# Normalising the softmax numerators on one engine, and the low part of the second half of P^T one step later

**Profile.** How to read it: one execution, slowest core, us unless ns; L and a number is a source line. 1 busy time by engine, 2 the same in 40 slices (tenths; PEclk the granted TensorE clock), 3 DMA queues, 4 the chain that set the end, 5 groups by cost and what they waited for, 6 DMA issues and landing times.

```text
span 188.8 us, 2664 instructions
## 1 busy us (share of the span) xinstructions
PE 168.4 (89%) x967; PEld 136.5 (72%) x967; DVE 129.7 (69%) x217; ACT 114.8 (61%) x210; POOL 49.0 (26%) x73
## 2 busy tenths in 40 slices
PE   7887894897999998999999998999999996785894
PEld 7756673676878787788887787788787774664694
DVE  1224487886697787876798788665988867867512
ACT  3031655677867875659767756587867755565610
POOL 1015030230440053302432052304430303203020
PEclk9997899999999999999999999999999999999999
DMA  4503000030000010000001010000001010000111
GB/s 135 171 0 115 0 0 0 0 110 3 5 0 0 0 54 5 0 0 3 0 0 56 0 56 5 0 0 2 3 2 56 0 56 3 0 0 0 56 59 56
DMA packets 2829, 4.76 MB, mean 25 GB/s; under 512 B 448, under 2 KB 1280, under 8 KB 2816
## 3 DMA queue, kind: packets, MB, share of 16 engines
q1 hardware_dynamic: 2304, 4.39, 6.6%
q10 hardware_dynamic: 512, 0.20, 0.6%
HBM read 2.49 MB, written 2.10 MB: 24 GB/s over the span
## 4 chain that ended last, share of the span: by engine, by line
DVE 29%; ACT 28%; PE 23%; issue 13%; POOL 4%; DMA 2%; ACTq 0%; POOLq 0%
ACT P L515 13%; DVE negmax L669 13%; DVE PT_lo L684 9%; ACT P L539 7%; ACT PT_hi L523 6%; POOL shift L808 4%; PE numer L336 3%; PE aux L343 2%; PE turned L317 2%; PE ring L223 2%; DMA pg_w<-pg_weights_dram 2%; DVE V_lo L656 2%; PE ring L229 2%; PE ring L225 2%; PE ring L224 2%
## 5 line engine op out<-in xcount | busy, mean ns | idle before, releaser
L684 DVE TENSOR_TENSOR PT_lo<-turned,PT_hi 128x512 fp32r<-128x512 f32 x62 | 42.4, 685 | 31.7 <-ACT PT_hi L523 31.7
L515 ACT ACTIVATE P<-ring,shift 128x1024 f32<-128x1024 f32 x32 | 35.7, 1116 | 24.0 <-POOL shift L808 23.9
L523 ACT ACTIVATE PT_hi<-turned 128x512 fp32r<-128x512 f32 x62 | 36.0, 591 | 17.7 <-PE turned L317 17.7
L317 PE MATMUL turned<-identity,P 128*128 128x128 f32 x256 | 38.6, 274 | 6.0 <-DVE P L677 5.5
L317 PEld LDWEIGHTS turned<-identity,P 128*128 128x128 f32 x256 | 31.0, 140 | 15.5 <-DVE P L677 7.6
L669 DVE TENSOR_REDUCE negmax<-ring 128x1 f32<-128x1024 f32 x32 | 38.9, 1217 | 4.4 <-PE ring L225 4.4
L808 POOL TENSOR_SCALAR shift<-negmax,rho 128x1 f32<-128x1 f32 x32 | 11.7, 365 | 113.6 <-DVE negmax L669 110.6
L223 PE MATMUL ring<-Z_hi,t_hi 128*128 128x512 f32 x64 | 27.8, 434 | 2.3 <-DVE t_lo L714 1.5
L677 DVE TENSOR_SCALAR P<-P,rden 128x512 f32<-128x512 f32 x32 | 27.7, 864 | 1.1
L225 PE MATMUL ring<-Z_lo,t_hi 128*128 128x512 f32 x64 | 25.6, 399 | 0.0
L224 PE MATMUL ring<-Z_hi,t_lo 128*128 128x512 f32 x64 | 25.3, 395 | 0.0
(11 more groups left out here) (114 smaller groups left out, 207.6 us busy)
## 6 DMA issues: line engine op xcount, KB each, us to landing
out_dram<-result SPq DMA_DIRECT2D x7, 256.0 KB, 2.0
X<-x_dram SPq DMA_DIRECT2D x3, 512.0 KB, 3.3
X<-x_dram SPq DMA_DIRECT2D x2, 256.0 KB, 4.0
out_dram<-result SPq DMA_DIRECT2D x1, 192.0 KB, 2.0
w<-weights_dram SPq DMA_DIRECT2D x1, 128.0 KB, 5.3
wi<-inner_dram ACTq DMA_DIRECT2D x1, 64.2 KB, 5.6
pg_w<-pg_weights_dram ACTq DMA_DIRECT2D x1, 64.0 KB, 3.5
pg_b<-pg_bias_dram ACTq DMA_DIRECT2D x1, 64.0 KB, 5.1
```

The source lines that it names most:

```text
L317: mm = nc.tensor.transpose(turned[:, j * TILE:(j + 1) * TILE], P[:, n % P_BUFFERS, j * TILE:(j + 1) * TILE], identity[:, :])
L515: nc.scalar.activation(P[:, n % P_BUFFERS, :], ring[:, n % 2, :], ACT.Exp, bias=shift[:, t:t + 1], accum_out=den[:, t:t + 1]).then_inc(pro ...
L523: nc.scalar.activation(PT_hi[:, group % GROUPS, half_chunks(half), k * TILE:(k + 1) * TILE], turned[:, columns(half)].rearrange("p (j r) - ...
L684: nc.vector.tensor_tensor(PT_lo[:, group % GROUPS, half_chunks(half), rows], turned[:, columns(half)].rearrange("p (j r) -> p j r", j=CHUN ...
```

**Timings so far.**

| | before |
|---|---|
| median of three runs | 190.7 us (190.29 to 191.82) |
| the profiled execution's own time | 190.62 us |
| its span in the profile | 188.8 us |
| TensorE busy | 168.4 us (89%) |
| VectorE busy | 129.7 us (69%) |
| ScalarE busy | 114.8 us (61%) |
| GpSimd busy | 49.0 us (26%) |
| chain that ended last | VectorE 29%, ScalarE 28%, TensorE 23%, issue 13% |
| row maximum (L669), one | 1217 ns |
| `PT_lo` (L684), one | 685 ns; 31.7 us of VectorE's idle time stands before it |

**Computes.**

```python
# first block, per image: gives x for the second one
pairwise_weight = jnp.matmul(theta_x, phi_x) / N
y = jnp.matmul(pairwise_weight, g_x)
out = x_flat + _conv1x1(y, out_w, out_b)

# second block
theta = conv1x1(x, theta_w, theta_b).reshape(n, c, hw)
phi = conv1x1(x, phi_w, phi_b).reshape(n, c, hw)
scores = jnp.einsum('ncp,ncq->npq', theta, phi) / jnp.sqrt(c)
attn = jax.nn.softmax(scores, axis=-1)
f = jnp.einsum('npq,ncq->ncp', attn, x.reshape(n, c, hw)).reshape(n, c, h, w)
result = conv1x1(f, conv1_w, conv1_b)
return x + result
```

**Modification.** VectorE normalises all 1024 columns of P in one operation, with one semaphore for both halves; ScalarE's operation for the second half is gone. The subtraction for the second half of tile n moves from the end of VectorE's step n to step n+1, behind the row maximum there and ahead of the first half of tile n+1; the last one stands behind the loop.

```diff
@@ turn, on TensorE
-                pe.wait_ge(probs_normed[half], n + 1)
+                if half == 0:
+                    pe.wait_ge(probs_normed, n + 1)
@@ ScalarE
-            def norm_half(n):
-                t = n % TILES
-                act.wait_ge(rden_ready, n + 1)
-                nc.scalar.activation(P[:, n % P_BUFFERS, columns(1)], P[:, n % P_BUFFERS, columns(1)], ACT.Copy,
-                                     scale=rden[:, t:t + 1]).then_inc(probs_normed[1], 1)
-
...
-            norm_half(0)
             exps(1)
...
                 if n + 2 < ALL:
                     exps(n + 2)
-                norm_half(n + 1)
                 high_turned(n, 1)
@@ norm, on VectorE
-                nc.vector.tensor_scalar(P[:, n % P_BUFFERS, columns(0)], P[:, n % P_BUFFERS, columns(0)],
-                                        rden[:, t:t + 1], None, ALU.mult).then_inc(probs_normed[0], 1)
+                nc.vector.tensor_scalar(P[:, n % P_BUFFERS, :], P[:, n % P_BUFFERS, :],
+                                        rden[:, t:t + 1], None, ALU.mult).then_inc(probs_normed, 1)
@@ VectorE's loop
                 if n + 2 < ALL:
                     row_max(n + 2)
+                if n >= 1:
+                    low_turned(n - 1, 1)
                 low_turned(n, 0)
                 if b + 1 < IMAGES:
                     job_one(b + 1, t)
                 norm(n + 1)
-                low_turned(n, 1)
                 if b + 1 < IMAGES:
                     job_two(b + 1, t)
+            low_turned(ALL - 2, 1)
```

More of the change, by code:

```diff
@@ L152, in build @@
         probs_ready, rden_ready = sem("probs_ready"), sem("rden_ready")
-        probs_normed = [sem(f"probs_normed{h}") for h in range(HALVES)]
+        probs_normed = sem("probs_normed")
         turned_ready, turned_hi, turned_lo = sem("turned_ready"), sem("turned_hi"), sem("turned_lo")
```

**Predicted.** The prediction took a closed 4.79 us loop to bound steps with few jobs, and TensorE those with jobs. Terms of -6, -2, -1 and +0.4 us made about minus 8 us: 182.5 us, range 178 to 189.

**Effect.** The kernel now needs 4.1% less time.

The changed kernel took 183.07 us (median; 182.15 to 183.74), against 190.52 us for the kernel before in the same series. The ratio is 0.9592, with a 95% interval of 0.9522 to 0.9662: 4.1% faster. The profiled execution's span fell from 188.8 to 181.9 us.

What follows compares the result with a forecast made beforehand.

Steps and rivals of the forecast that it cites:

- The loop and its opening: In steps with few jobs, a 4.79 us round over VectorE and ScalarE is opened, bringing light steps to about 3.9 us.
- the new wait of about 0.2 us: Second-half transposes need the row maximum and PT_lo done, 1.8 us behind the scores; 0.2 us per step allowed.
- Minus 6 us for seven light steps of the last image: The last image's seven or so steps without jobs fall from 4.79 to about 3.9 us each.
- 0.4 us more at the end: The end of the kernel gets 0.4 us longer.
- Minus 2 us in the first four steps: The first four steps, which have no attend, gain perhaps 0.5 us each.
- The steps with jobs as full on TensorE, minus 1 us: The 24 steps with jobs leave TensorE 0.6 us idle in 20; at most about 1 us gained per image, some given back.
- VectorE's cost, forecast as 0.43 us a step: VectorE's normalising grows by 512 columns, 0.43 us more per step; VectorE reaches 88% in the middle stretch, still under TensorE.
- The way to slower: Normalising stretches proportionally, VectorE limits steps with jobs and holds up aux: about 194 us; slower by over 1%, chance 0.09.

**Why the prediction was right, and where its sum was wrong.**

The kernel became 4.1% faster (190.5 to 183.1 us; predicted 182.5, range 178 to 189).

**The main cause.** Before the change the steps in which TensorE had less than 4.8 us of work went round a closed loop: row maximum, shift, exponential, ScalarE's normalising of 512 columns, PT_hi, then PT_lo of the second half, and only behind that the next row maximum, because VectorE takes its instructions in order. A round took 4.79 us; TensorE can do a light step in 3.69. The change takes ScalarE's 0.61 us out of this loop and opens it at PT_lo, and in the light steps a round of 3.96 us is left. Three kernels show that the loop was the cause and ScalarE's work was not. With nothing but the order of two ScalarE operations exchanged, so that PT_hi came ahead of the normalising, the kernel took 181.5 us (ratio 0.955), though ScalarE had as much to do as before. With PT_lo moved alone and the normalising left split, it took 185.4 us (0.974). With all the normalising on VectorE the ratio was 0.957, and with a useless 0.52 us ScalarE operation put ahead of PT_hi in that kernel it was 0.9905.

Point by point:

- **The loop and its opening, forecast to bring the light steps to about 3.9 us: right.** The new round in the light steps (row maximum 1.22, PT_lo 0.61, transposes 0.66, scores about 1.4 us) measured 3.96 us, and 3.9 had been forecast, with the new wait of about 0.2 us that turned out to be 0.27. When the two PT_lo operations were exchanged, which puts one more into that round, it took 4.56 us and the kernel was back at the time of before (ratio 1.002).
- **Minus 6 us for seven light steps of the last image, and 0.4 us more at the end: too large.** These stretches gave 3.9 us in all, of which 2.5 us in the five steps from tile 26 to 31. The rate after was right, the number and the starting point were not. On TensorE's timeline the first three of those five steps took 3.88, 3.69 and 4.59 us before, so they weren't yet held to the round of 4.79; together they gained 0.27 us. The fourth gained 1.37 us (6.04 to 4.67) and was a case of its own: in it a normalising of 2.43 us before, and of 2.12 after, held the transposes. With the order alone that step took 4.33 us, with the normalising alone 5.73. Only the fifth (4.78 to 3.96 us) went as forecast.
- **Minus 2 us in the first four steps: wrong.** They gave 0.2 us. With the normalising alone they gave 1.5 us (21.26 to 19.80), so what was missed is the cost of the order part: the steps of tiles 4 and 5 took 4.11 and 5.49 us before, 4.03 and 4.71 with the normalising alone, and 4.49 and 5.24 with the whole change. PT_lo ahead of the transposes gives back there most of what the loop had gained. A likely reason, not tested, is that these steps have no product with V behind which the longer wait could pass.
- **The steps with jobs as full on TensorE, minus 1 us: wrong, and this is the step that failed most.** Behind the first four steps they gave 2.7 us (0.56 + 0.95 + 1.23). The forecast took TensorE's busy time, 19.4 of 20 us, for its load, and so its idle time for the most that could be gained. In tiles 10 to 18 that idle time was 1.11 of 40.61 us. The whole change gained 0.95 there and kept under it, but only because PT_lo in its new place cost as much again: with the normalising moved alone, the same eight tiles took 38.71 us, 1.90 less, for the same matmuls. The loop had held these steps too, and the round of 4.79 us had itself been read in one of them (111 to 116 us, third image). The profile gives a score matmul 0.39 us, and they start every 0.23 us, so a wait of up to 0.16 us behind one leaves no gap in the busy time. The Trainium skill, page "Perfetto Trace Analysis", section "Identifying the Most-Contended Engine", warns that matmul busy time is no good measure of how close TensorE is to its limit, as pipelined instructions look smaller in the trace. The warning holds here; its reason is turned round, as they look longer than the distance between their starts.
- **The total was right in part by luck.** The terms were -6, -2, -1 and +0.4, which is -8.6 and was called about -8; the measured ones are -3.9 (with the end), -0.2 and -2.7, with the start -6.9 us in the span. Two terms were too large by 1.7 and 1.8 us and one too small by 1.7, and these partly cancelled.
- **VectorE's cost, forecast as 0.43 us a step: smaller.** The second 512 columns cost 0.27 us at the least (0.752 against 0.485 us). So 0.22 of the 0.485 us don't come with the columns, and nearly all of it had been taken for columns. The Trainium skill, page "VectorE: DVE Perf Modes", section "The perf-mode tier table (the rule you actually need)", states that such an operation on fp32 data in SBUF runs at twice the basic rate; 512 columns in 0.267 us is 1.92 columns per ns, and 1.92 is twice the clock of 0.96 GHz which that page's "Specifications" give, so the trace agrees.
- **The way to slower, normalising stretched in proportion to its width and the `aux` bank held up: did not come about as a slowdown.** All 32 normalisings together grew from 27.7 to 30.6 us. The stretch comes from a GpSimd operation in flight and not from the width, as the last section shows. The hold-up of `aux` did appear, by way of the two PT_lo ahead of the jobs, and cost 0.43 us in one step of eight.

The two parts of the change attack the same loop, so their gains don't add: the normalising alone gives ratio 0.957, the order alone 0.974, both 0.959 and 0.965 in two series. Once the loop is down to 4.19 us, only one of the eight steps of an image with jobs is shorter than it on TensorE (3.68 us); four are shorter than 4.79 us. Opening it further gains only in the last image (0.5 us), and PT_lo in its new place costs about 0.95 us an image in the second and third (39.66 against 38.71 us for eight tiles) and more in the first. That the whole change is slower than its normalising part is clear in these step lengths. The medians say the same (183.0 against 181.9 us, on different chips), with intervals that overlap; the lowest times at the same mean granted clock of 0.99 are 183.6 and 180.7 us.

**What to carry to other kernels.**

Write out the closed loop over the engines, with what each engine's program order adds to it, and compare its round with what the limiting engine needs for each single step, not with the average. Here the average step of 4.84 us was already longer than the round of 4.79, and yet four steps of eight were held; work on the loop pays in the steps that are shorter than it. Inside the loop the place of an operation counts and not its engine's load: exchanging two ScalarE instructions gave here all that moving one of them to another engine gave (181.5 and 181.9 us). Judge the room on TensorE by the distance between the starts of the same matmul in successive steps, not by the busy share: 39.50 of 40.61 us busy here hid a gain of 1.90.

**What the runs showed of the hardware.**

In these traces a VectorE normalising that starts while a GpSimd operation runs ends only behind that operation, later by about the time of its own columns. The timelines of the kernel before, GpSimd and VectorE (start us, length us):

```profile
158.98 2.42 POOL L859 TENSOR_TENSOR V_last<-V_hi,V_lo 128x1024 f32<-128x1024 f32 x1
...
159.26 2.43 DVE L677 TENSOR_SCALAR P<-P,rden 128x512 f32<-128x512 f32 x1
```

and of the kernel with only the normalising moved, where it is twice as wide:

```profile
149.12 2.39 POOL L852 TENSOR_TENSOR V_last<-V_hi,V_lo 128x1024 f32<-128x1024 f32 x1
```

```profile
149.39 2.67 DVE L670 TENSOR_SCALAR P<-P,rden 128x1024 f32<-128x1024 f32 x1
```

GpSimd ends at 161.40 and 151.51 us, VectorE at 161.69 and 152.06 us: 0.29 us later with 512 columns, 0.55 us later with 1024. The difference, 0.26 us, is the clean cost of 512 columns (0.27 us). So the wait is for what is left of GpSimd's operation, whatever VectorE's width. The Trainium skill, page "SBUF — State Buffer", section "SBUF: two separate sides", says that VectorE and GpSimd share a pair of SBUF ports, which an operation of VectorE in a two-port mode, or one of GpSimd, holds for the whole instruction if it starts first; these rows agree. That is why twice the columns didn't cost twice the time in the steps where GpSimd was at work.

The order on VectorE also decides how much of GpSimd's operation is left when the normalising comes. All 32 together took 27.7 us before and 35.9 us with only the normalising moved, 0.26 us more each. They took 22.1 us with only the order changed, 5.5 us less for the same columns, and 30.6 us with both: the two effects add.
